# Rows of y as two float32r parts, with a gather ring of four units, in a graph layer and mixture-of-experts kernel

**Profile.** The page is one execution under the profiler, slowest core; times in us unless marked ns, Lnnn a source line. Parts: engine busy times, 40 slices in busy tenths (PEclk is TensorE's granted clock), DMA queues, the critical chain, the costliest instruction groups (busy, mean ns, idle before and its releaser), DMA issues.

```text
span 2106.8 us, 39654 instructions
## 1 busy us (share of the span) xinstructions
PE 1793.8 (85%) x10576; PEld 1512.1 (72%) x10576; DVE 1007.2 (48%) x2239; ACT 867.1 (41%) x2514; POOL 1219.0 (58%) x1141
## 2 busy tenths in 40 slices
PE   6867988789777698767776678999999999999998
PEld 4635775577545475556555567899999999999997
DVE  7858866888556785643444356631111111111111
ACT  5812751167311264511111167654444444444443
POOL 2166666678776677766676662344454455445443
PEclk9979998999888897887897787999999999999999
DMA  9233233332333323334444365762444242433421
GB/s 309 88 86 88 81 86 91 88 86 84 92 92 90 88 83 90 88 88 125 116 125 117 93 200 186 241 219 51 106 119 119 38 118 37 120 94 60 115 42 19
DMA packets 113103, 224.21 MB, mean 106 GB/s; under 512 B 27286, under 2 KB 76604, under 8 KB 107094
## 3 DMA queue, kind: packets, MB, share of 16 engines
q0 software_dynamic: 61152, 129.45, 24.9%
q1 hardware_dynamic: 31568, 74.06, 10.4%
q10 hardware_dynamic: 20262, 19.24, 2.9%
HBM read 371.77 MB, written 34.91 MB: 193 GB/s over the span
## 4 chain that ended last, share of the span: by engine, by line
PE 66%; issue 10%; DVE 8%; another core or an unknown queue 4%; POOL 3%; ACT 2%; DMA 2%; DVEq 1%; SPq 1%; ACTq 0%; POOLq 0%
PE bank L1208 19%; PE bank L1243 18%; PE bank L1259 17%; PE bank L1000 5%; POOL arena L619 3%; DVE agg L1858 2%; PE bank L1084 2%; PE bank L1231 1%; DVE arena L1568 1%; DVE arena L1364 1%; ACT arena L759 1%; DVEq L1856 1%; PE bank L1046 1%; DMA gw<-in_gw2t 1%
## 5 line engine op out<-in xcount | busy, mean ns | idle before, releaser
L619 POOL DMA_INDIRECT arena<-ytab,arena x784 | 826.3, 1054 | 353.7 <-issue 211.3
L1208 PE MATMUL bank<-arena 128*128 x2356 | 671.8, 425 | 126.3 <-ACT arena L759 59.0
L1208 PEld LDWEIGHTS bank<-arena 128*128 128x128 f32 x2356 | 470.7, 212 | 231.7 <-issue 166.8
L893 ACT ACTIVATE arena<-bank,agg 128x128 f32<-128x128 f32 x840 | 308.5, 368 | 407.1 <-PE bank L1243 338.2
L759 ACT ACTIVATE arena<-arena 128x1024 f32<-128x1024 f16 x148 | 156.3, 1056 | 680.0 <-DVE arena L1568 446.2
L1858 DVE TENSOR_TENSOR agg<-agg,bank 128x257 f32 x589 | 247.1, 420 | 393.6 <-PE bank L1208 176.8
L1243 PEld LDWEIGHTS bank<-arena,agg 128*128 128x128 f32 x3360 | 392.5, 192 | 5.4 <-issue 0.2
L1243 PE MATMUL bank<-arena,agg 128*128 128x128 f32 x3360 | 394.4, 276 | 0.0
L1259 PE MATMUL bank<-agg,arena 128*128 128x256 f32 x1680 | 380.2, 379 | 0.3 <-DMA agg<-in_b 0.3
L652 POOL DMA_INDIRECT out<-arena x105 | 171.0, 1629 | 326.1 <-issue 244.6
L1259 PEld LDWEIGHTS bank<-agg,arena 128*128 128x128 f32 x1680 | 311.0, 190 | 38.7 <-DMA agg<-in_b 0.8
(11 more groups left out here) (265 smaller groups left out, 1489.2 us busy)
## 6 DMA issues: line engine op xcount, KB each, us to landing
agg<-in_w SPq DMA_DIRECT2D x210, 1024.0 KB
agg<-in_b SPq DMA_DIRECT2D x105, 128.0 KB
arena<-ytab,arena POOLq DMA_INDIRECT x784
ytab<-arena SPq DMA_DIRECT2D x12, 512.0 KB, 3.2
arena<-in_xt ACTq DMA_DIRECT2D x24, 256.0 KB
node<-in_x SPq DMA_DIRECT2D x6, 896.0 KB, 12.3
agg<-in_xt SPq DMA_DIRECT2D x6, 896.0 KB, 12.9
out<-node ACTq DMA_DIRECT2D x6, 896.0 KB
```

Source lines behind the costliest of these rows:

```text
L619: pool.indirect_dma_start(out=rows[:, v % RU, h, 0:D], out_offset=None, in_=ytab[:, :], in_offset=bass.IndirectOffsetOnAxis(ap=rowidx[g % ...
L893: act.activation(hT[:, m, :], hidden_bank(j, m)[:, 0:T], ACT.Relu, bias=b1b[:, b, m:m + 1]).then_inc(s_fr, 1)
L1208: mm = pe.matmul(bank[bank_of(n)][:, 0:W], onehot[n // QUAD % 2][:, n % QUAD, h, :], pair[:, h * W:(h + 1) * W], start=(h == 0), stop=(h = ...
```

**Old kernel.**

- median of 3 runs: 2115.05 us (2109.92 to 2116.06)
- profiled execution, its time: 2108.54 us
- profiled execution, its span: 2106.8 us
- mean granted TensorE clock: 0.92 of full speed
- PE busy: 1793.8 us (85%)
- DVE busy: 1007.2 us (48%)
- ACT busy: 867.1 us (41%)
- POOL busy: 1219.0 us (58%)
- DMA moved: 224.21 MB, 106 GB/s on average

**Reference program.**

```python
xn = layernorm(x)
agg = segment_sum(xn[dst], src, 6250)          # src is sorted, dst picks the neighbour
mean = agg / maximum(count(src), 1)[:, None]
x = x + xn @ W1.T + b1 + mean @ W2.T + b2
xn = layernorm(x)
# 8 experts, hidden size 1024, each node goes to its best 2
x = x + sum_e combine[:, e] * (relu(xn @ w1[e].T + b1[e]) @ w2[e].T + b2[e])
```

**Change tried.** A row of y is stored as two float32r parts, 512 values in all, so a row of `ytab` has 2 KB where it had 1 KB. ScalarE writes the high part as it leaves PSUM, VectorE computes the low part (the product again, minus the high part) from PSUM, and y is computed on six PSUM banks instead of four. Each half of a segment is two matmuls on float32r operands (low part and ones, 258 columns; high part, 256 columns) instead of one float32 matmul of 257 columns, which the chip's trace shows as two instructions. The ring has four slots, each twice as large as before, and a unit is looked at for freeing when the next one has landed, instead of four later. The buffers of y lie in the memory of the ring and of the one-hot matrices, so the first widening waits for the stores of y.

```diff
-RU = 8
-BACK = 4
+RU = 4
+BACK = 1
...
-    ytab = nc.dram_tensor("ytab", [NP, D], F32, kind="Internal").ap()
+    ytab = nc.dram_tensor("ytab", [NP, 2 * D], F32, kind="Internal").ap()
...
+        rows_flat = sb("rows", [P, RU * HALVES * WP], F32R)
+        onehot_flat = sb("onehot", [P, 2 * QUAD * HALVES * P], F32R)
...
# SyncE, store_y
-                sp.wait_ge(s_y, 4 * j + n)
+                sp.wait_ge(s_ylow, 4 * j + n)
...
# GpSimd
-                        pool.indirect_dma_start(out=rows[:, v % RU, h, 0:D], out_offset=None, in_=ytab[:, :],
+                        pool.indirect_dma_start(out=rows[:, v % RU, h, 0:2 * D].bitcast(F32), out_offset=None, in_=ytab[:, :],
...
# ScalarE
-                act.activation(ybuf[:, t % YB, :], bank[t % 4][:, 0:D], ACT.Copy, scale=rstd[:, t:t + 1]).then_inc(s_y, 1)
+                act.activation(ybuf[t // 4 % 3][:, t % 4, 1], bank[Y_BANKS[t % NY]][:, 0:D], ACT.Copy, scale=rstd[:, t:t + 1]).then_inc(s_y, 1)
...
+            act.wait_ge(s_yst[2], 16 * 4)
             lanes_widened(0)
...
# TensorE, y_part
-                if t >= 4:
-                    pe.wait_ge(s_y, t - 3)
+                if t >= NY:
+                    pe.wait_ge(s_ylow, t - NY + 1)
...
# TensorE, segments
-            pe.wait_ge(s_y, NT)
+            pe.wait_ge(s_ylow, NT)
...
                     for h in range(HALVES):
-                        mm = pe.matmul(bank[bank_of(n)][:, 0:W], onehot[n // QUAD % 2][:, n % QUAD, h, :], pair[:, h * W:(h + 1) * W],
-                                       start=(h == 0), stop=(h == HALVES - 1))
+                        lanes, a = onehot[:, n // QUAD % 2, n % QUAD, h, :], h * WP
+                        pe.matmul(bank[bank_of(n)][:, 0:WP - D], lanes, pair[:, a + D:a + WP], start=(h == 0), stop=False)
+                        mm = pe.matmul(bank[bank_of(n)][:, 0:D], lanes, pair[:, a:a + D], start=False, stop=(h == HALVES - 1))
...
# VectorE
+            def keep_y_low(t):
+
+                v.wait_ge(s_y, t + 1)
+                v.scalar_tensor_tensor(out=ybuf[t // 4 % 3][:, t % 4, 0], in0=bank[Y_BANKS[t % NY]][:, 0:D], scalar=rstd[:, t:t + 1],
+                                       in1=ybuf[t // 4 % 3][:, t % 4, 1].bitcast(F32), op0=ALU.mult, op1=ALU.subtract).then_inc(s_ylow, 1)
...
             for t in range(RT[0] + 1):
+                keep_y_low_to(7 - NY + 2 - (-24 * t // (RT[0] + 1)))
                 rank_slot(0, t)
...
             for i in range(PT[0]):
+                keep_y_low_to(FIRST_PLACED[0] - 4 + i)
                 place_tile(0, i)
...
+            keep_y_low_to(NT)
             rows_listed(0)
```

More of the change, by code:

```diff
@@ L10 @@
 F16 = mybir.dt.float16
+F32R = mybir.dt.float32r
 I32 = mybir.dt.int32
@@ L28 @@
 W = D + 1
+WP = 2 * D + 2
 EPS = 1e-5
@@ L69 @@
 YB = 12
+Y_BANKS = SEG_BANKS
+NY = len(Y_BANKS)
 AHEAD = 10
@@ L241, in gnn_moe @@
         gate_b = sb("gate_b", [P, E])
-        ROOM = 23100
+        rows_flat = sb("rows", [P, RU * HALVES * WP], F32R)
+        rows = rows_flat[:, :].rearrange("p (r h w) -> p r h w", h=HALVES, w=WP)
+        onehot_flat = sb("onehot", [P, 2 * QUAD * HALVES * P], F32R)
+        onehot = onehot_flat[:, :].rearrange("p (b k h m) -> p b k h m", b=2, h=HALVES, m=P)
+        ybuf = [a[:, 0:4 * 2 * D].rearrange("p (u s d) -> p u s d", s=2, d=D)
+                for a in (rows_flat[:, 0:4 * 2 * D], rows_flat[:, 4 * 2 * D:8 * 2 * D], onehot_flat)]
+        ROOM = 16940
         arena = sb("arena", [P, ROOM])
@@ L255, in take16 @@
             return take(-(-n // 2), F16)[:, 0:n]
-        rows_flat = take(RU * HALVES * W)
-        rows = rows_flat.rearrange("p (r h w) -> p r h w", h=HALVES, w=W)
         free_from = room[0]
@@ L285, in gnn_moe @@
         onehot16 = [take16(QUAD * HALVES * P).rearrange("p (k m) -> p k m", m=P) for _ in range(2)]
-        onehot = [take(QUAD * HALVES * P).rearrange("p (k h m) -> p k h m", h=HALVES, m=P) for _ in range(2)]
-        junk = [onehot[k // 8][:, k % 8 // 2, k % 2].bitcast(F16) for k in range(2 * U)]
         rowidx = [take(CHMAX, I32) for _ in range(2)]
         lane2 = [take16(SMAX * HALVES * 2).rearrange("p (k h r) -> p k h r", h=HALVES, r=2) for _ in range(2)]
+        used_to = room[0]
         offs, slot = ([take(SMAX, I32) for _ in range(2)] for _ in range(2))
@@ L303, in gnn_moe @@
         edge_b = take(2)
[L305 to L309, removed]
+        room[0] = free_to
+        junk = [take16(D) for _ in range(2 * U)]
+        assert room[0] <= used_to
+        room[0] = free_to
         hT = take(HB * T).rearrange("p (k n) -> p k n", k=HB)
@@ L312, in gnn_moe @@
         ysb = take(2 * TT * D).rearrange("p (b n d) -> p b n d", b=2, n=TT)
-        assert room[0] <= free_from
+        assert room[0] <= used_to
         room[0] = free_from
@@ L375, in gnn_moe @@
         s_w2s, s_w2c = sem("w2_summed"), sem("w2_centred")
-        s_mm, s_y = (sem(n) for n in ("linear_done", "y_copied"))
+        s_mm, s_y, s_ylow = (sem(n) for n in ("linear_done", "y_high_kept", "y_low_kept"))
         s_xt = [sem(f"xt_in{i}") for i in range(NB)]
@@ L453, in store_y @@
                 n = min(4, NT - 4 * j)
-                sp.wait_ge(s_y, 4 * j + n)
+                sp.wait_ge(s_ylow, 4 * j + n)
                 b = j % 3
-                sp.dma_start(y_v[:, 4 * j:4 * j + n, :], ybuf[:, 4 * b:4 * b + n, :]).then_inc(s_yst[b], 16)
+                sp.dma_start(y_v[:, 4 * j:4 * j + n, :],
+                             ybuf[b][:, 0:n].rearrange("p u s d -> p u (s d)").bitcast(F32)).then_inc(s_yst[b], 16)
             for i in range(NB):
@@ L608, in _ @@
                 pool.wait_ge(s_yst[b], 16 * (5 if b == 0 else 4))
-            pool.memset(rows[:, :, :, D:W], 1.0).then_inc(s_ones, 1)
+            pool.memset(rows[:, :, :, 2 * D:WP].bitcast(F32), 1.0).then_inc(s_ones, 1)
             for g in G:
@@ L758, in lanes_widened @@
                     act.wait_ge(s_agg, QUAD * (q - 1))
-                act.activation(onehot[q % 2].rearrange("p k h m -> p (k h) m"), onehot16[q % 2], ACT.Copy).then_inc(s_oh, 1)
+                act.activation(onehot[:, q % 2].rearrange("p k h m -> p (k h) m"), onehot16[q % 2], ACT.Copy).then_inc(s_oh, 1)
             def turned_in(p):
@@ L1042, in y_part @@
                     pe.wait_ge(s_xt[i], 16)
-                if t >= 4:
-                    pe.wait_ge(s_y, t - 3)
+                if t >= NY:
+                    pe.wait_ge(s_ylow, t - NY + 1)
                 for k in range(DK):
-                    mm = pe.matmul(bank[t % 4][:, 0:D], xT[:, i, k, u * P:(u + 1) * P], gw[:, 1, k, :],
+                    mm = pe.matmul(bank[Y_BANKS[t % NY]][:, 0:D], xT[:, i, k, u * P:(u + 1) * P], gw[:, 1, k, :],
                                    start=(k == 0), stop=(k == DK - 1))
@@ L1197, in _ @@
                         m = min(16, SEGS[g] - k)
-                        at = loaded(ENG.PE, slot[g % 2], k, m, (RU - 1) * HALVES * W)
+                        at = loaded(ENG.PE, slot[g % 2], k, m, (RU - 1) * HALVES * WP)
                         upto = [n_units & COUNTS for n_units in loaded(ENG.PE, need[g % 2], k // 2, m // 2, UNIT0[NG])]
@@ L1205, in _ @@
                         pe.wait_ge(s_sum, free_after(n))
-                    pair = rows_flat[:, bass.ds(at[k % 16], HALVES * W)]
+                    pair = rows_flat[:, bass.ds(at[k % 16], HALVES * WP)]
                     for h in range(HALVES):
-                        mm = pe.matmul(bank[bank_of(n)][:, 0:W], onehot[n // QUAD % 2][:, n % QUAD, h, :], pair[:, h * W:(h + 1) * W],
-                                       start=(h == 0), stop=(h == HALVES - 1))
+                        lanes, a = onehot[:, n // QUAD % 2, n % QUAD, h, :], h * WP
+                        pe.matmul(bank[bank_of(n)][:, 0:WP - D], lanes, pair[:, a + D:a + WP], start=(h == 0), stop=False)
+                        mm = pe.matmul(bank[bank_of(n)][:, 0:D], lanes, pair[:, a:a + D], start=False, stop=(h == HALVES - 1))
                     mm.then_inc(s_agg, 1)
@@ L1438, in segment_units @@
                 step(v.tensor_scalar(slot_t[0:1, 0:n], unit_i[0:1, 0:n], RU - 1, None, ALU.bitwise_and))
-                begun(v.tensor_scalar(slot[b][0:1, 0:n], slot_t[0:1, 0:n], HALVES * W, None, ALU.mult))
+                begun(v.tensor_scalar(slot[b][0:1, 0:n], slot_t[0:1, 0:n], HALVES * WP, None, ALU.mult))
             def segment_bounds(s):
@@ L1495, in sums, with keep_y_low_to @@
                 v.tensor_reduce(total[:, at], node[:, at, :], AX.X, ALU.add).then_inc(s_sumx, 1)
+            low_kept = Count()
+            def keep_y_low(t):
+                v.wait_ge(s_y, t + 1)
+                v.scalar_tensor_tensor(out=ybuf[t // 4 % 3][:, t % 4, 0], in0=bank[Y_BANKS[t % NY]][:, 0:D], scalar=rstd[:, t:t + 1],
+                                       in1=ybuf[t // 4 % 3][:, t % 4, 1].bitcast(F32), op0=ALU.mult, op1=ALU.subtract).then_inc(s_ylow, 1)
+            def keep_y_low_to(t):
+                while low_kept.value() < min(t, NT):
```

(2 more changed lines are left out.)

**Predicted.** GpSimd's issue of 784 gathers was taken to bound the segment stage. 2115 + 45 (gathers and products) + 20 (y table) = 2180, shaded to 2155 us; range 2045 to 2250, slower 0.57, faster 0.36.

**After the run.** Change in run time: +1.2%.

The changed kernel takes 2140.1 us (median; 2137.39 to 2142.5) against 2114.95 for the kernel before (six runs of each), a ratio of 1.0124 with a 95% interval of 1.011 to 1.0137. The span of its profiled execution is 2133.4 us, 26.6 longer than before; the mean granted TensorE clock is 0.854.

The account below looks back on a forecast made before the run.

Parts of the forecast that it names:

- The larger term: Segment stage, gathers with products: 120 to 180 us of new waits against 105 us won, so about 45 us longer.
- the smaller one: Building of the y table, ahead of the gathers: doubled bytes and 49 low parts on VectorE, plus 20 us.
- Its size of one low part: Building of y on VectorE: 49 low parts at an estimated 0.45 us each.
- the cost is the engine's own time: Building of y: low parts counted as VectorE's added work, 49 of 0.45 us, within the plus 20 us.
- The doubled table: Stores of y: bytes double where the store already held the chain for 11.41 us; part of the plus 20 us.
- What bounds the gathers: Segment stage: GpSimd's 784 gathers, 1065 ns plus about 0.3 us each, make 1070 of 1120 us however fast TensorE is.
- The small ring: Segment stage: slots asked for again after three units instead of seven, about 1 us slack, 120 to 180 us new waits.
- each stop of TensorE: Segment stage: stops such as 145.5 us in 100 pieces, partly hidden by the deep ring, now mostly stop GpSimd.
- The gain of the products: Segment products on TensorE: cost about half, some 330 us less work; about 105 us of GpSimd's waits can be won.
- Bytes: Gathers on GpSimd: same 1065 ns plus about 0.3 us reckoned per gather; landing estimated at 4 us for 2 KB rows.

**Why the prediction was right, and where its steps failed.**

The forecast was 2155 us (a sum of 2180, shaded), slower with a chance of 0.57; 2140.1 was measured, slower by 1.24%, inside the range of 2045 to 2250. The direction came out, partly by luck. The sum had two terms: 45 us more in the gathers and their products, where 9.5 us less was measured, and 20 us more ahead of them, where it was 36.2. The larger term had the wrong sign, the smaller one was mis-sized the other way, and the errors offset each other.

**The main cause: the low parts of y, ahead of the first gather.** The first gather starts at 144.5 us instead of 108.3, 36.2 us later, and the whole span is 26.6 us longer. With the low parts left out, and with them the waits of TensorE and of the stores for them, the first gather came at 112.3 us and the kernel took 0.9976 of the time of the kernel before instead of 1.0124. The prediction had 20 us for this, the doubled stores included. Its size of one low part was about right: 49 of an estimated 0.45 us, 0.41 us in the chain, and VectorE's busy time grew by 20.1 us (1007.2 to 1027.3). The step that failed is that the cost is the engine's own time. TensorE does the y products and the rank products (a step in building the lists) in one fixed order, and the y product of block t now waits for the low part of block t-6 on VectorE; VectorE makes low parts only between two rank slots (its share of the same step), and each slot waits for a rank product that stands behind y products on TensorE. So the two engines took turns: VectorE's waits for rank products rose from 4.3 to 21.2 us. These 16.9 us and the 20.1 us of work make 37.0, close to the 36.2 us that were lost. With TensorE's rank products moved three blocks of y ahead, and no work taken away, those waits fell to 2.3 us and the first gather came at 128.8 us, 15.7 earlier. So the order makes about 15.7 us of the loss; that the rest is VectorE's own work on the low parts fits its 20.1 us, but was not tested apart. TensorE also ran slower ahead of the first gather (granted clock 0.89 instead of 0.98, y products of 435 ns instead of 395); what this adds was not tested either.

**The doubled table.** The prediction put part of its 20 us on the stores of y, since one store had held the chain for 11.41 us. That was wrong: without low parts, but with the doubled stores and six PSUM banks, only 4.0 us are left against the kernel before. The last store, 4.55 us, does end the chain, but it starts late because of the low parts.

**What bounds the gathers.** The prediction said that GpSimd issues 784 gathers and needs about 1070 us for them whatever TensorE does. That was right in kind and decides where the gain went, though the stretch that it reckoned with, 1120 us, was 1177.5 in the kernel before. GpSimd was busy or issuing for 1038 us (825.2 and 212.7) of the 1183.4 us between the first and the last gather. With every second gather left out, the stretch from the first gather to the expert network fell from 1204.1 to 946.3 us in the changed kernel and from 1213.6 to 939.5 in the kernel before.

**The small ring.** The prediction expected 120 to 180 us of new waits from four slots in place of eight; this step failed. The kernel before with nothing but the ring of four took 0.9993 [0.9974, 1.0013] of its time, and the changed kernel with eight slots and 1 KB rows was no faster (1.0151 against 1.0124). GpSimd's waits for slots were 136.9 us before and 146.7 after. The prediction took most of each stop of TensorE as passed on to GpSimd, and it read these stops from the idle time of the weight loads (145.5 us without a releaser in the profile, from 300 to 1200 us), where the products' own row shows 30.5 us of that kind. It also left out the end of the stretch: from the last gather to the expert network it took 36.1 us with eight slots and 20.7 with four. In the changed kernel this is where 15.4 us went; it is no gain of the ring by itself, for the ring of four alone had a short end (19.8 us) and the last gather later, with the same total.

**The gain of the products.** The prediction expected about 330 us less work for TensorE, of which GpSimd's waits would let at most 105 us show. Neither came. The float32r products do start at about half the distance at the same clock, 0.12 against 0.217 us. But TensorE was not what the stretch waited for, so the gain turned into waits for rows, 182.4 us from 300 to 1200 us. Idle TensorE also ran slower: the granted clock from 200 to 1300 us fell from 0.87 to 0.77, and behind a wait of 3.39 us the products ran at the lower clock level, 0.215 us apart, as slow as the float32 ones at the upper. From 200 to 1300 us TensorE's busy time fell by 107 us only (856.6 to 749.5). The Trainium skill's "TensorE: Matmul & The Clock Gate", in "Part 1: The HAM clock gate", describes this gate: 1.2 GHz when idle, 2.4 GHz when busy; the stretches with granted clocks of 0.50 and 1.00 agree. Even with half of the gathers left out the faster products gained nothing (946.3 us with them, 939.5 with float32).

**Bytes.** The prediction let a gather cost GpSimd the same for 2 KB rows, and it did: 1053 ns against 1054, over all 784. The Trainium skill's "DMA: Bandwidth & Descriptors", in "SWDGE vs HWDGE vs iDMA", says that for such transfers a core of GpSimd computes the descriptor bytes in software; a time that did not grow with the bytes moved does not contradict it, and no run here varied the number of rows in a gather.

Left open is why GpSimd waits 137 to 172 us for slots whatever the ring and the products, and what sets the pace of the changed kernel once half of its gathers are gone.

**What to carry to other kernels.**

Before speeding up an engine, take out part of the work of the one that feeds it: with half the gathers gone the stretch fell by 258 us, while products at half the distance, with the smaller ring, moved it by under 10. When a step is given to an engine that already trades results with another, look at both engines' program order: 15.7 of the 36.2 us lost here were turn-taking that three blocks of lead removed. A deep ring in front of a steady producer can be worth nothing: four slots instead of eight left the time at 0.9993.

**What the runs showed of the hardware that was not expected.**

Doubling the bytes of a gather (all transfers together rose from 102 to 188 GB/s from 200 to 1300 us) left its time on GpSimd at 1.05 us. In the changed kernel TensorE had less to do in a stretch that waits for rows, and its granted clock there fell from 0.87 to 0.77, so that matmuls which had nothing to do with the change ran longer too: the self part's products of the layer, 417 ns each before (300 to 1200 us), took 504 ns after.
